# A graph-attention layer on one core: row scores a sixth of a chunk earlier, mask matmuls of 250 columns, and weighted sums turned by VectorE and gathered by on-chip DMAs

## The chip, the cores and the metric

The kernel runs on one core of a Trainium2 chip. The metric is the device time of one execution in microseconds (us). Before the change it was 4821.7 us, the median of three runs (4816.09 to 4822.11).

## The reference

For each of 8 graphs with 3000 nodes and 64 features, four attention heads of width 16 are computed under a 0/1 adjacency matrix; then come a bias, a relu, the residual and a layer norm:

```
x: (8, 3000, 64), adj: (8, 3000, 3000), all float32; H=4 heads, OUT=ATT=16
feats  = einsum('bnf,hfo->bhno', x, kernel)
scores = einsum('hbnd,hbdm->hbnm', x@attention_kernel, x@attention_kernel_2)
masked = leaky_relu(adj*scores, 0.2) / sqrt(16), and -1e9 where adj == 0
attn   = softmax(masked, axis=-1) * (adj != 0)
y      = relu(einsum('bhnm,bhmo->bhno', attn, feats) + bias)
out    = layernorm(x + concat_heads(y), eps=1e-5)      # no scale, no shift
```

## The kernel before

The program is written engine by engine; semaphores order the engines, and the order inside each engine is the order of the code. Each graph is cut into 6 chunks of 500 query nodes (SPAN), so there are 48 chunks in all. A chunk's 500 queries are four blocks of 125 (BLOCKS, ROWS). For each chunk the kernel walks over 24 tiles of 125 key nodes (t = 0 to 23).

**What one tile does.** The scores stand turned: keys on the partitions, queries along the columns. A PSUM buffer `tile_ps[half]` holds two heads, so a tile has two halves. TensorE computes the scores of a half (`tile_score`, L763, two matmuls of 500 columns), ScalarE makes the leaky relu in place (`leaky`, L500), TensorE adds the mask and a per-query shift in the same buffer (`tile_mask`, L774, eight matmuls of 125 columns, one for each block and head: the stationary operand is a piece of `pen`, the moving one is `diag`, a diagonal with three extra rows that carry the shift), ScalarE takes the exponential into `probs` (`exps`, L508), and TensorE multiplies with the values (`weigh`, L794, float32, four heads side by side in the array), adding up over the 24 tiles in `sums_ps`. `weigh` of a tile is issued in the next tile's turn. The value matrix has a column of ones, which gives the softmax denominators.

**What must be known before a chunk's masks.** The shift is each query's masked row maximum. So for each chunk TensorE also computes 96 row scores (`row_score`, L744, one matmul of 500 columns: 4 blocks x 4 heads x 6 groups of 500 keys) into a ring of three PSUM buffers (`row_ps`, RING), and VectorE adds the mask and takes the maximum of each (`row_masked_max`, L570). They are computed one chunk ahead and spread over the tiles by written-out counts (`NEXT_ROWS`, and `STEP_ROWS` in chunks that also prepare the next graph): 2 in tile 0, 4 or 5 in the others, none in tile 23. Then VectorE gathers the maxima (`row_maxima`, L580), TensorE turns them (`turn_maxima`, L753, in tile 23), VectorE splits the shift into three bf16 parts (`make_shift`, L588 to L602), and SP's queue moves these into the three rows of `diag` with three small DMAs (`move_shift`, L302). The first mask of the next chunk waits for these DMAs (L770).

**Masks.** GpSimd turns loaded adjacency rows into `pen` (`penalty`, L408; 8 for each chunk, half a block each). `pen` has two sides of four blocks; a chunk's masks overwrite those of two chunks earlier, and wait until that one's last mask matmul is over.

**A chunk's end.** ScalarE copies `sums_ps` to SBUF (`copy_sums`, L516), TensorE turns it by four transposes (`turn_sums`, L806, in tile 1 of the next chunk), VectorE divides by the denominators (`normalise`, L611 to L615), GpSimd adds bias and residual (`residual`, L416 to L422, after six of the next chunk's eight penalties), VectorE takes the statistics (`statistics`, L624, in tile 8), GpSimd normalises (`normalised`, L428 to L437), SP stores.

**Preparing the next graph.** In chunks 0, 1 and 2 of each graph but the last, three "visits" compute its queries, keys and values (VISITS: in tiles 2, 6 and 10). They use the same ring. At the program's start the first graph is prepared, and chunk 0's 96 row scores run with nothing beside them.

**SP's queue**, in order, for each chunk: queries, six adjacency loads (`load_adj`, each waits until the penalty two before it is made), store, x, parts and keys of the next graph, the first two adjacency loads of the next chunk, `move_shift`.

Of the kernel before, what the change touches and what calls it, by code (L numbers as in the profile page):

```python
# [16 lines left out]
WIDE = 128  # L17
PAD = N + 8
# [7 lines left out]
NEXT_ROWS = (2,) + (4, 4, 4, 5) * 5 + (4, 5) + (0,)  # L26

STEP_ROWS = (2,) + (4, 4, 4, 5, 4, 4, 2) + (5, 4, 4, 5, 4) * 2 + (5, 4, 4, 5, 5) + (0,)


def gat_kernel(nc, x, adj, w_feat, w_self, w_other, bias, out):
# [13 lines left out]
    with ctx:  # L45
# [10 lines left out]
        bias_rows = sb("bias_rows", [ROWS, BLOCKS, HEADS * OUT])  # L56
        minus_half = sb("minus_half", [ROWS, BLOCKS])
# [5 lines left out]
        pen = sb("pen", [128, 2, BLOCKS, PAD], bf16)  # L63
        adj_in = sb("adj_in", [ROWS, 2, N // 2])
        probs = sb("probs", [128, 2, HEADS, SPAN])
# [8 lines left out]
        sums = sb("sums", [128, SPAN])  # L74

        x_in = sb("x_in", [ROWS, 2, BLOCKS, F])
        den = sb("den", [ROWS, 2, GROUPS])
        attended = sb("attended", [ROWS, 2, BLOCKS * F])
        pre = sb("pre", [ROWS, BLOCKS * F])
        pre2 = sb("pre2", [ROWS, 2, BLOCKS, F])  # L80
        bn = sb("bn", [ROWS, 2, BLOCKS, 6])
        moments = sb("moments", [ROWS, 2, BLOCKS, 2])
        spread = sb("spread", [ROWS, 2, 2, BLOCKS])
        y_out = sb("y_out", [ROWS, 2, BLOCKS, F])
# [10 lines left out]
        xT_first = probs[0:F, :, :, :].rearrange("p a h n -> p (a h n)")  # L95
# [39 lines left out]
        sums_copied = sem("sums_copied")  # L135
# [32 lines left out]
        def ring_order():  # L168
# [10 lines left out]
            for chunk in range(ALL_CHUNKS):  # L179
                for t in range(TILES):  # L180
                    for i in rows_in(chunk, t):
                        yield "row", chunk + 1, i
                    if t == 1 and chunk >= 1:
                        yield "final", chunk - 1, 0
# [8 lines left out]
            yield "final", ALL_CHUNKS - 1, 0  # L193
# [3 lines left out]
        def parts_of(b, s):  # L197
            return parts_first[:, s, :, :] if b == 0 else parts[:, s % 2, :, :]

# [10 lines left out]
        def penalties_before(chunk, r, half):  # L210
            return chunk * 2 * BLOCKS + (half * BLOCKS + r if chunk == 0 else 2 * r + half)

# [40 lines left out]
        def _(sp):  # L253
# [30 lines left out]
            def load_x(chunk):  # L284
                if chunk >= 2:
                    sp.wait_ge(out_step, (chunk - 2) * POOL_STEPS + 3)
                sp.dma_start(x_in[:, chunk % 2, :, :],
                             x_rows[chunk * SPAN:(chunk + 1) * SPAN, :].rearrange("(r p) f -> p r f", p=ROWS)
                             ).then_inc(x_loaded[chunk % 2], 16)

            def store_out(chunk):
                sp.wait_ge(out_step, (chunk + 1) * POOL_STEPS)
                sp.dma_start(out_rows[chunk * SPAN:(chunk + 1) * SPAN, :].rearrange("(r p) f -> p r f", p=ROWS),
                             y_out[:, chunk % 2, :, :]).then_inc(out_stored[chunk % 2], 16)
# [45 lines left out]
            for r in range(BLOCKS):  # L340
                sp.dma_start(bias_rows[:, r, :],
                             bias.rearrange("a b h o -> (a b) (h o)").broadcast_to([ROWS, HEADS * OUT])
                             ).then_inc(bias_loaded, 16)
            move_shift(0)
            for chunk in range(ALL_CHUNKS):
# [16 lines left out]
                if chunk + 2 < ALL_CHUNKS:  # L362
                    for i in range(2):
                        load_adj(sp, (chunk + 2) * 2 * BLOCKS + i)
                if chunk + 1 < ALL_CHUNKS:
                    for step in steps_in(chunk + 1):
                        load_step(*step)
                    move_shift(chunk + 1)
            store_out(ALL_CHUNKS - 1)
            for a in range(2):  # L370
                sp.wait_ge(out_stored[a], ALL_CHUNKS // 2 * 16)

        @block.gpsimd
        def _(pool):
# [10 lines left out]

            make_values(0, 0)
            pool.memset(pen[:, :, :, N:PAD], 0.0).then_inc(pads_made, 1)
# [11 lines left out]
            def penalty(i):  # L399
# [5 lines left out]
                if chunk >= 2:  # L405
                    pool.wait_ge(tile_masked, (chunk - 1) * TILES * 2)
                    pool.wait_ge(row_emptied, SLOT["row", chunk - 2, SLOTS - 1] + 1)
                pool.tensor_scalar(pen[0:ROWS, chunk % 2, r, half * (N // 2):(half + 1) * (N // 2)],  # L408
                                   adj_in[:, i % 2, :], -1.0, PENALTY, ALU.add, ALU.mult).then_inc(pen_ready, 1)

            def residual(chunk):
# [3 lines left out]
                pool.wait_ge(row_emptied, SLOT["final", chunk, 0] + 1)  # L415
                pool.tensor_tensor(pre[:, :], attended[:, j, :], bias_rows[:, :, :].rearrange("p r f -> p (r f)"),  # L416
# [4 lines left out]
                pool.wait_ge(x_loaded[j], (chunk // 2 + 1) * 16)  # L421
# [3 lines left out]
            def normalised(chunk):  # L425
# [8 lines left out]
                if chunk >= 2:  # L434
                    pool.wait_ge(out_stored[j], (chunk // 2) * 16)
# [6 lines left out]
            pool.memset(pen[96:128, 0, 0:2, 0:N], 1.0).then_inc(pads_made, 1)  # L442
# [436 lines left out]
```

## Time and profile before

| | before |
|---|---|
| time, median of 3 runs | 4821.7 us |
| time of the profiled execution | 4822.43 us |
| its span, first to last instruction | 4820.6 us |
| busy: TensorE, ScalarE, VectorE, GpSimd | 98%, 92%, 66%, 19% of the span |
| granted TensorE clock, mean | 0.998 |
| DMA moved | 382.29 MB |
| chain that ended last: TensorE's share | 88% |

The profile is one execution. A busy TensorE is not TensorE at its peak: matmuls are pipelined, so the time that one costs is read from the distance between the starts of neighbours in a timeline, not from its length.

### The profile page before, as it was taken

Reading aid. Unit: us, or ns where it says so; the run is one execution under the profiler, and the core shown is the slowest. Engines: PE = TensorE matmul, PEld = TensorE weight load, DVE = VectorE, ACT = ScalarE, POOL = GpSimd, SP = SyncE. Lnnn points to the kernel's source line nnn. Section 1 sums busy time; section 2 is a strip of 40 time slices with the busy share of each in tenths; the row PEclk is TensorE's granted clock in tenths of the full one; section 3 lists DMA queues with packets and bytes.
Section 4 is the critical chain, followed back from the end, with each engine's and each line's share of the span. In section 5 each row is a group of like instructions: output and inputs, shape, how many; then the busy total and the mean of one; then the engine's idle time right before and its main releaser. Section 6 shows DMA issues by size and latency. Waiting matters only on the chain.

```text
span 4820.6 us, 115412 instructions
## 1 busy us (share of the span) xinstructions
PE 4712.3 (98%) x46908; PEld 2279.1 (47%) x46908; DVE 3205.6 (66%) x10252; ACT 4412.6 (92%) x4689; POOL 936.1 (19%) x929
## 2 busy tenths in 40 slices
PE   7999999999999999999999999999999999999998
PEld 2444444444444444444444444444444444444443
DVE  6676667666666666666666666666666666666661
ACT  1999999999999999999999999999999999999998
POOL 3221122111221122111211121112211221112110
PEclk9999999999999999999999999999999999999999
DMA  6334232332332332324232252223422334223210
GB/s 144 90 77 92 59 95 73 87 83 77 83 87 66 85 98 68 81 64 109 74 83 66 70 119 73 68 66 94 95 74 67 85 87 98 58 73 84 73 41 3
DMA packets 197389, 382.29 MB, mean 79 GB/s; under 512 B 99192, under 2 KB 145272, under 8 KB 196856
## 3 DMA queue, kind: packets, MB, share of 16 engines
q1 hardware_dynamic: 193012, 365.87, 30.8%
q10 hardware_dynamic: 3844, 9.04, 0.8%
q8 instruction: 368, 6.03, 0.6%
q14 instruction: 165, 1.35, 0.1%
HBM read 346.59 MB, written 24.58 MB: 77 GB/s over the span
## 4 chain that ended last, share of the span: by engine, by line
PE 88%; DVE 5%; DMA 2%; ACT 2%; issue 1%; SPq 1%; ACTq 0%; POOL 0%; DVEq 0%; POOLq 0%
PE sums_ps L794 24%; PE tile L774 22%; PE tile L763 20%; PE row L744 19%; DVE unread L570 3%; DMA diag<-shift_parts_sb 2%; SPq L302 1%; ACT tile L500 1%; PE row L806 1%; ACT probs L508 1%; PE row L716 0%; PE row L724 0%; DVE shift_rest L597 0%; DVE shift_parts_sb L602 0%; DVE shift_rest L588 0%
## 5 line engine op out<-in xcount | busy, mean ns | idle before, releaser
L570 DVE CUSTOM_DVE_ANT_0 unread<-row,pen 125x500 bf16<-125x500 f32 x4608 | 2925.1, 676 | 1356.8 <-PE row L744 1353.4
L500 ACT ACTIVATE tile<-tile 125x1000 f32<-125x1000 f32 x2304 | 2178.0, 987 | 255.2 <-PE tile L763 191.6
L508 ACT ACTIVATE probs<-tile 125x1000 f32<-125x1000 f32 x2304 | 2224.3, 1003 | 136.3 <-PE tile L774 30.5
L774 PEld LDWEIGHTS tile<-diag,pen 128*128 128x128 bf16 x18432 | 1126.5, 98 | 764.7 <-ACT tile L500 459.0
L774 PE MATMUL tile<-diag,pen 128*128 128x125 bf16 x18432 | 1426.3, 219 | 29.1 <-DMA diag<-shift_parts_sb 24.1
L794 PE MATMUL sums_ps<-probs,v_sb 125*32 125x250 f32 x18432 | 1450.2, 386 | 0.7 <-ACT probs L508 0.7
L763 PE MATMUL tile<-q_sb,k_sb 128*128 128x500 bf16 x4608 | 1357.0, 377 | 18.1 <-ACT probs L508 17.5
L744 PE MATMUL row<-k_sb,q_sb 128*128 128x500 bf16 x4608 | 1349.3, 378 | 0.5
L408 POOL TENSOR_SCALAR pen<-adj_in 125x1500 bf16<-125x1500 f32 x384 | 553.1, 1440 | 3189.2 <-PE tile L774 2466.6
L763 PEld LDWEIGHTS tile<-q_sb,k_sb 128*128 128x128 bf16 x4608 | 356.5, 98 | 723.4 <-ACT probs L508 357.8
L794 PEld LDWEIGHTS sums_ps<-probs,v_sb 125*32 125x32 f32 x18432 | 363.1, 108 | 597.6 <-issue 460.0
L744 PEld LDWEIGHTS row<-k_sb,q_sb 128*128 128x128 bf16 x4608 | 406.0, 98 | 318.5 <-DVE block_max L570 44.2
L570 DVE DVE_READ_ACCUMULATOR2_ANT block_max<- 125x1 f32 x4608 | 383.6, 83 | 0.0
L437 POOL TENSOR_SCALAR y_out<-pre,moments,spread 125x64 f32<-125x64 f32 x192 | 108.5, 582 | 5.2
L428 POOL TENSOR_SCALAR spread<-moments 125x4 f32<-125x4 f32 x48 | 10.8, 226 | 507.7 <-DVE moments L627 507.7
L611 DVE TENSOR_SCALAR den<-row 125x16 f32<-125x16 f32 x48 | 8.4, 175 | 116.8 <-PE row L806 116.8
L416 POOL TENSOR_TENSOR pre<-attended,bias_rows 125x256 f32<-125x256 f32 x48 | 34.9, 728 | 145.5 <-DVE attended L615 141.8
L431 POOL TENSOR_TENSOR spread<-spread,minus_half 125x4 f32<-125x4 f32 x48 | 49.8, 1037 | 4.0
L397 POOL TENSOR_TENSOR parts<-rest,parts 128x500 bf16<-128x500 f32 x42 | 47.7, 1135 | 3.5
L419 POOL TENSOR_SCALAR pre<-pre 125x256 f32<-125x256 f32 x48 | 41.1, 857 | 4.2
L546 DVE CAST parts<-row 128x500 bf16<-128x500 f32 x42 | 28.3, 674 | 20.3 <-PE row L716 20.3
L753 PE MATMUL row<-ident,row_max 125*16 125x125 f32 x48 | 12.9, 269 | 27.6 <-DVE row_max L580 27.6
(55 smaller groups left out, 575.5 us busy)
## 6 DMA issues: line engine op xcount, KB each, us to landing
adj_in<-in_adj SPq DMA_DIRECT2D x374, 656.2 KB
adj_in<-in_adj SPq DMA_DIRECT2D x374, 76.2 KB
k_sb<-qk_parts SPq DMA_DIRECT2D x224, 93.8 KB, 4.9
q_sb<-qk_parts SPq DMA_DIRECT2D x96, 187.5 KB, 3.4
qk_parts<-parts SPq DMA_DIRECT2D x126, 125.0 KB
adj_in<-in_adj ACTq DMA_DIRECT2D x10, 656.2 KB
q_sb<-qk_parts SPq DMA_DIRECT2D x48, 125.0 KB, 3.8
x_in<-in_x SPq DMA_DIRECT2D x48, 125.0 KB
```

What stands on the lines that cost most here:

```text
L302: sp.dma_start(diag[ROWS + k:ROWS + k + 1, a, :, :, :].rearrange("k r h p -> k (r h) p"), shift_parts[:, a, k, :]).then_inc(shift_loaded[a ...
L408: pool.tensor_scalar(pen[0:ROWS, chunk % 2, r, half * (N // 2):(half + 1) * (N // 2)], adj_in[:, i % 2, :], -1.0, PENALTY, ALU.add, ALU.mu ...
L431: pool.tensor_tensor(spread[:, j, 1, :], spread[:, j, 0, :], minus_half[:, :], ALU.pow).then_inc(out_step, 1)
L437: pool.tensor_scalar(y_out[:, j, r, :], pre2[:, j, r, :], moments[:, j, r, 0:1], spread[:, j, 1, r:r + 1], ALU.subtract, ALU.mult).then_in ...
L500: act.activation(tile_ps[t % 2][0:ROWS, :, 0:SPAN], tile_ps[t % 2][0:ROWS, :, 0:SPAN], ACT.Prelu, scale=1.0 / SLOPE, alpha=SLOPE).then_inc ...
L508: act.activation(probs[0:ROWS, quad % 2, 2 * half:2 * half + 2, :], tile_ps[t % 2][0:ROWS, :, 0:SPAN], ACT.Exp, scale=SLOPE / ATT ** 0.5). ...
L570: dve.tensor_tensor_reduce(out=unread[:, n % RING, :], in0=row_ps[n % RING][0:ROWS, 0:SPAN], in1=pen[0:ROWS, chunk % 2, r, g * SPAN:(g + 1 ...
L744: pe.matmul(row_ps[n % RING][:, 0:SPAN], q_sb[:, chunk % 3, h, r * ROWS:r * ROWS + WIDE], k_sb[:, b % 2, h, g * SPAN:(g + 1) * SPAN], star ...
L763: last = pe.matmul(tile_ps[half][:, e, 0:SPAN], k_sb[:, b % 2, h, t * ROWS:t * ROWS + WIDE], q_sb[:, chunk % 3, h, 0:SPAN], start=True, st ...
L774: last = pe.matmul(tile_ps[half][:, e, r * ROWS:(r + 1) * ROWS], pen[:, chunk % 2, r, t * ROWS:t * ROWS + WIDE], diag[:, chunk % 2, r, 2 * ...
L794: last = pe.matmul(sums_ps[VW * h:VW * h + VW, cols], v_sb[:, b % 2, h, t, :], probs[0:ROWS, quad % 2, h, cols], start=(t == 0 and half == 0),
L806: last = pe.transpose(row_ps[n % RING][0:ROWS, r * 128:(r + 1) * 128], sums[:, r * ROWS:(r + 1) * ROWS], ident[:, :])
```

## The change

Four things are changed together.

1. Row scores stand 16 further in front: a chunk's tiles compute the last 80 of the next chunk and the first 16 of the one after it, four in each of the 24 tiles (in chunks with visits 2, 5, 5 in tiles 7 to 9). `pen` becomes nine slots, used round robin. The maxima are turned and the shift is made and sent in tile 21 (TURN) in place of tile 23.
2. `tile_ps` holds its columns as block, head, query (before: head, block, query). So the four mask matmuls of a half have 250 columns (before: eight of 125), and a score matmul of 500 columns becomes two of 250, each of which writes two stretches of 125. `probs` has the same order, and `weigh` reads two stretches of 125.
3. The weighted sums are turned by one VectorE transpose in squares of 32 from PSUM into `turned` (before: a ScalarE copy and four TensorE transposes). VectorE divides there, and 16 DMAs on SP's queue bring the pieces (32 partitions, four runs of 64 bytes) to the right partitions of `attended`. They stand after the first two of SP's six adjacency loads. The output's rows are now laid in blocks of 128, so x and out move with two DMAs each.
4. At the start GpSimd makes all six splits before it makes the third penalty; before, it made the third and the fourth between the splits. The memset that fills the ones rows of `pen` covers five slots (before four).

```diff
+AHEAD = 16
+PEN_SLOTS = 2 * BLOCKS + 1
+TURN = 21
+ROWS_EACH = (4,) * 24
+ROWS_STEPS = (4,) * 7 + (2, 5, 5) + (4,) * 14
+ROWS_START = (4,) * 4 + (5,) * 3 + (2,) + (5,) * 15 + (4,)
...
         def rows_in(chunk, t):
-            if chunk + 1 == ALL_CHUNKS:
-                return range(0)
-            counts = STEP_ROWS if steps_in(chunk) else NEXT_ROWS
-            return range(sum(counts[:t]), sum(counts[:t + 1]))
+            counts = ROWS_START if chunk == 0 else ROWS_STEPS if steps_in(chunk) else ROWS_EACH
+            base = (chunk + 1) * SLOTS + (AHEAD if chunk > 0 else 0)
+            first, last = base + sum(counts[:t]), base + sum(counts[:t + 1])
+            return [divmod(n, SLOTS) for n in range(first, min(last, ALL_CHUNKS * SLOTS))]
...
+            def move_attended(chunk):
+                j = chunk % 2
+                sp.wait_ge(divided_ready, chunk + 1)
+                if chunk >= 2:
+                    sp.wait_ge(out_step, (chunk - 2) * POOL_STEPS + 1)
+                for h in range(HEADS):
+                    from_head = divided[32 * h:32 * h + 32, :, :].rearrange("n (r q) o -> n q r o", q=4)
+                    for q in range(4):
+                        sp.dma_start(attended[32 * q:32 * q + 32, j, :, h * OUT:(h + 1) * OUT], from_head[:, q, :, :]
+                                     ).then_inc(attended_moved[j], 16)
...
-                if chunk + 1 < ALL_CHUNKS:
-                    for i in range(2, 2 * BLOCKS):
-                        load_adj(sp, (chunk + 1) * 2 * BLOCKS + i)
+                loads = [i for i in penalties_in(chunk)[0 if chunk == 0 else 2:] if i >= 2 * BLOCKS + 2]
+                for i in loads[:2]:
+                    load_adj(sp, i)
+                if chunk >= 1:
+                    move_attended(chunk - 1)
+                for i in loads[2:]:
+                    load_adj(sp, i)
...
             for s in range(STEPS):
                 split(0, s)
-                if s in (1, 3):
-                    penalty(2 + s // 2)
-            for i in range(4, 2 * BLOCKS):
+            for i in range(2, 2 * BLOCKS):
                 penalty(i)
...
-            def copy_sums(chunk):
-                act.wait_ge(weighted, (chunk + 1) * TILES)
-                if chunk >= 1:
-                    act.wait_ge(row_filled, SLOT["final", chunk - 1, 0] + 1)
-                act.activation(sums[:, :], sums_ps[:, 0:SPAN], ACT.Copy).then_inc(sums_copied, 1)
...
+            def turn_sums(chunk):
+                dve.wait_ge(weighted, (chunk + 1) * TILES)
+                if chunk >= 1:
+                    dve.wait_ge(divided_ready, chunk)
+                dve.transpose(turned[:, :, :].rearrange("p g c -> p (g c)"), sums_ps[:, :]).then_inc(sums_turned, 1)
...
                 for t in range(TILES):
-                    for i in rows_in(chunk, t):
-                        row_masked_max(chunk + 1, i)
-                        if i == SLOTS - 1:
+                    if t == 1 and chunk >= 1:
+                        turn_sums(chunk - 1)
+                    for row in rows_in(chunk, t):
+                        row_masked_max(*row)
+                        if row == (chunk + 1, SLOTS - 1):
                             row_maxima(chunk + 1)
...
                 for e in range(2):
                     h = 2 * half + e
-                    last = pe.matmul(tile_ps[half][:, e, 0:SPAN], k_sb[:, b % 2, h, t * ROWS:t * ROWS + WIDE],
-                                     q_sb[:, chunk % 3, h, 0:SPAN], start=True, stop=True)
+                    for k in range(2):
+                        last = pe.matmul(
+                            tile_ps[half][:, k, 0:SPAN].rearrange("p (j e n) -> p j e n", j=2, e=2)[:, :, e, :],
+                            k_sb[:, b % 2, h, t * ROWS:t * ROWS + WIDE],
+                            q_sb[:, chunk % 3, h, k * HALF:(k + 1) * HALF].rearrange("p (j n) -> p j n", j=2),
+                            start=(e == 0), stop=True, skip_group_check=True)
...
                 for r in range(BLOCKS):
-                    for e in range(2):
-                        last = pe.matmul(tile_ps[half][:, e, r * ROWS:(r + 1) * ROWS],
-                                         pen[:, chunk % 2, r, t * ROWS:t * ROWS + WIDE],
-                                         diag[:, chunk % 2, r, 2 * half + e, :], start=False, stop=True,
-                                         skip_group_check=True)
+                    last = pe.matmul(tile_ps[half][:, r // 2, r % 2 * HALF:(r % 2 + 1) * HALF],
+                                     pen[:, pen_slot(chunk, r), t * ROWS:t * ROWS + WIDE],
+                                     diag[:, chunk % 2, r, 2 * half:2 * half + 2, :].rearrange("p e n -> p (e n)"),
+                                     start=False, stop=True, skip_group_check=True)
...
                 if t == 0 and chunk >= 1:
-                    pe.wait_ge(sums_copied, chunk)
+                    pe.wait_ge(sums_turned, chunk)
...
                     tile_score(chunk, t, 0)
                     shared = len(steps_in(chunk)) > 0 and t == VISITS["Q"] + 1
-                    for i in rows[0:2] if t > 0 and not shared else []:
-                        row_score(chunk + 1, i)
-                    if t == TILES - 1 and chunk + 1 < ALL_CHUNKS:
-                        turn_maxima(chunk + 1)
+                    for row in rows[0:2] if not shared else []:
+                        row_score(*row)
                     tile_score(chunk, t, 1)
...
-                    if t == 1 and chunk >= 1:
-                        turn_sums(chunk - 1)
+                    if t == TURN and chunk + 1 < ALL_CHUNKS:
+                        turn_maxima(chunk + 1)
```

## Rows read from the trace of the kernel before

**Rows 1.** Part 1 of the page: busy time, share of the span, instructions
```profile
PE 4712.3 (98%) x46908; PEld 2279.1 (47%) x46908; DVE 3205.6 (66%) x10252; ACT 4412.6 (92%) x4689; POOL 936.1 (19%) x929
```
**Rows 2.** Timeline, TensorE, one tile: start, length, engine, line, operation, tiles, shape, count
```profile
1866.26 0.63 PE L794 MATMUL sums_ps<-probs,v_sb 125*32 125x250 f32 x8
1866.83 0.62 PE L774 MATMUL tile<-diag,pen 128*128 128x125 bf16 x8
1867.29 0.58 PE L744 MATMUL row<-k_sb,q_sb 128*128 128x500 bf16 x2
1867.71 0.61 PE L774 MATMUL tile<-diag,pen 128*128 128x125 bf16 x8
...
1870.18 0.63 PE L794 MATMUL sums_ps<-probs,v_sb 125*32 125x250 f32 x8
```
**Rows 3.** Timeline, ScalarE, last chunk (no row scores)
```profile
4761.82 1.90 ACT L500 ACTIVATE tile<-tile 125x1000 f32<-125x1000 f32 x2
...
4765.52 1.90 ACT L500 ACTIVATE tile<-tile 125x1000 f32<-125x1000 f32 x2
```
**Rows 4.** Chain in order of time, longest pieces, at chunk starts: start, length, what
```profile
109.73 1.85 DMA diag<-shift_parts_sb
210.26 2.01 DMA diag<-shift_parts_sb
...
2174.98 1.89 SPq L302
...
3157.08 1.86 DMA diag<-shift_parts_sb
3256.35 1.84 DMA diag<-shift_parts_sb
...
4039.56 1.85 DMA diag<-shift_parts_sb
4136.06 1.83 DMA diag<-shift_parts_sb
...
4715.86 1.84 DMA diag<-shift_parts_sb
```
**Rows 5.** Timeline, TensorE, from one chunk to the next; in brackets idle time, releaser
```profile
1874.09 0.27 PE L753 MATMUL row<-ident,row_max 125*16 125x125 f32 x1 [0.55 <-DVE row_max L580]
...
1879.30 0.62 PE L774 MATMUL tile<-diag,pen 128*128 128x125 bf16 x8 [0.25 <-DMA diag<-shift_parts_sb]
```
**Rows 6.** Timeline, VectorE, first and last of the shift's six steps
```profile
1874.39 0.28 DVE L588 TENSOR_SCALAR shift_rest<-row 16x125 f32<-16x125 f32 x1 [0.60 <-PE row L753]
...
1875.89 0.28 DVE L602 TENSOR_TENSOR shift_parts_sb<-shift_rest,shift_parts_sb 16x125 bf16<-16x125 f32 x1
```
**Rows 7.** Timeline, ScalarE, program end
```profile
4807.52 0.59 ACT L516 ACTIVATE sums<-sums_ps 128x500 f32<-128x500 f32 x1 [1.17 <-PE sums_ps L794]
```
**Rows 8.** Groups of instructions: shape, count, busy us, mean ns, idle before
```profile
L538 DVE COPY xT<-row 128x500 f32<-128x500 f32 x21 | 14.3, 679 | 10.8 <-PE row L689 10.8
```
**Rows 9.** Timeline, VectorE, the chunk of Rows 12: division and statistics
```profile
2380.48 0.42 DVE L615 TENSOR_TENSOR attended<-row,den 125x256 f32<-125x256 f32 x1
...
2408.12 0.60 DVE L624 BATCH_NORM_STATS2 bn<-pre 125x6 f32<-125x64 f32 x4
```
**Rows 10.** Timeline, VectorE, last row score of the tile in Rows 2
```profile
1868.30 0.68 DVE L570 CUSTOM_DVE_ANT_0 unread<-row,pen 125x500 bf16<-125x500 f32 x1
```
**Rows 11.** Timeline, SP's queue, the loads of one graph's keys
```profile
453.49 16.97 SPq L249 DMA_DIRECT2D k_sb<-qk_parts  x32
```
**Rows 12.** Timeline, GpSimd, a chunk's first penalties and its residual
```profile
2370.61 2.96 POOL L408 TENSOR_SCALAR pen<-adj_in 125x1500 bf16<-125x1500 f32 x2 [54.18 <-PE tile L774]
2380.17 1.44 POOL L408 TENSOR_SCALAR pen<-adj_in 125x1500 bf16<-125x1500 f32 x1 [6.60 <-DMA adj_in<-in_adj]
...
2393.32 0.72 POOL L422 TENSOR_TENSOR pre<-pre,x_in 125x256 f32<-125x256 f32 x1
```
**Rows 13.** Timeline, VectorE, program start
```profile
38.02 0.68 DVE L550 TENSOR_TENSOR rest<-row,k_sb 128x500 f32<-128x500 f32 x1 [10.43 <-POOL k_sb L397]
```

More of the change, by code:

```diff
@@ L134, in gat_kernel @@
         weighted = sem("weighted")
-        sums_copied = sem("sums_copied")
+        sums_turned = sem("sums_turned")
+        sums_cleared = sem("sums_cleared")
+        divided_ready = sem("divided_ready")
+        attended_moved = [sem(f"attended_moved{a}") for a in range(2)]
+        x_cleared = sem("x_cleared")
         den_step = sem("den_step")
@@ L198, in parts_of, with nodes_of @@
             return parts_first[:, s, :, :] if b == 0 else parts[:, s % 2, :, :]
+        def nodes_of(buffer, rows, chunk):
+            first, last = chunk * SPAN, (chunk + 1) * SPAN
+            return ((buffer[:, 0:3, :], rows[first:last - LAST, :].rearrange("(r p) f -> p r f", p=LANES)),
+                    (buffer[0:LAST, 3, :], rows[last - LAST:last, :]))
         def alone(engine, semaphore, value):
@@ L211, in penalties_before, with penalties_in @@
             return chunk * 2 * BLOCKS + (half * BLOCKS + r if chunk == 0 else 2 * r + half)
+        def penalties_in(chunk):
+            first = (chunk + 1) * 2 * BLOCKS + (2 if chunk > 0 else 0)
+            return range(first, min((chunk + 2) * 2 * BLOCKS + 2, ALL_CHUNKS * 2 * BLOCKS))
         def load_adj(engine, i):
@@ L361, in _ @@
                         load_k(sp, b + 1, h)
-                if chunk + 2 < ALL_CHUNKS:
-                    for i in range(2):
-                        load_adj(sp, (chunk + 2) * 2 * BLOCKS + i)
+                if chunk + 1 < ALL_CHUNKS:
+                    for i in penalties_in(chunk + 1)[0:2]:
+                        load_adj(sp, i)
                 if chunk + 1 < ALL_CHUNKS:
@@ L404, in penalty @@
                     pool.wait_ge(ones_made, 1)
[L405 to L408, printed above, removed]
+                old = (chunk * BLOCKS + r - PEN_SLOTS) // BLOCKS
+                if old >= 0:
+                    pool.wait_ge(tile_masked, (old + 1) * TILES * 2)
+                    pool.wait_ge(row_emptied, SLOT["row", old, SLOTS - 1] + 1)
+                pool.tensor_scalar(pen[0:ROWS, pen_slot(chunk, r), half * (N // 2):(half + 1) * (N // 2)],
                                    adj_in[:, i % 2, :], -1.0, PENALTY, ALU.add, ALU.mult).then_inc(pen_ready, 1)
@@ L434, in normalised @@
                 if chunk >= 2:
[L435 removed]
+                    pool.wait_ge(out_stored[j], (chunk // 2) * 32)
                 for r in range(BLOCKS):
@@ L461, in _ @@
             pool.wait_ge(pads_made, 5)
-            pool.memset(pen[96:128, 1, :, 0:N], 1.0).then_inc(pads_made, 1)
+            pool.memset(pen[96:128, BLOCKS:PEN_SLOTS, 0:N], 1.0).then_inc(pads_made, 1)
             pool.wait_ge(pads_made, 6)
             for chunk in range(ALL_CHUNKS):
-                for r in range(BLOCKS):
-                    if chunk + 1 < ALL_CHUNKS:
-                        penalty(((chunk + 1) * BLOCKS + r) * 2)
-                        penalty(((chunk + 1) * BLOCKS + r) * 2 + 1)
-                    if r == 2 and chunk >= 1:
-                        residual(chunk - 1)
+                made = penalties_in(chunk)
+                for i in made[:6]:
+                    penalty(i)
+                if chunk >= 1:
+                    residual(chunk - 1)
+                for i in made[6:]:
+                    penalty(i)
                 if chunk >= 1:
@@ L524, in _ @@
                     exps(2 * quad + 1)
-                    if t == 0 and chunk >= 1:
-                        copy_sums(chunk - 1)
-            copy_sums(ALL_CHUNKS - 1)
         @block.vector
@@ L651, in _ @@
                         statistics(chunk - 1)
-                    if t == TILES - 1 and chunk + 1 < ALL_CHUNKS:
+                    if t == TURN and chunk + 1 < ALL_CHUNKS:
                         make_shift(chunk + 1)
@@ L794, in weigh @@
                     last = pe.matmul(sums_ps[VW * h:VW * h + VW, cols], v_sb[:, b % 2, h, t, :],
-                                     probs[0:ROWS, quad % 2, h, cols], start=(t == 0 and half == 0),
+                                     probs[0:ROWS, quad % 2, h // 2, 2 * half:2 * half + 2, h % 2, :], start=(t == 0 and half == 0),
                                      stop=(t == TILES - 1), tile_position=(0, VW * h), skip_group_check=True)
@@ L798, in weigh @@
                     last.then_inc(weighted, 1)
-            def turn_sums(chunk):
-                n = SLOT["final", chunk, 0]
-                alone(pe, sums_copied, chunk + 1)
-                if n >= RING:
-                    alone(pe, row_emptied, n - RING + 1)
-                for r in range(BLOCKS):
-                    last = pe.transpose(row_ps[n % RING][0:ROWS, r * 128:(r + 1) * 128],
-                                        sums[:, r * ROWS:(r + 1) * ROWS], ident[:, :])
-                last.then_inc(row_filled, 1)
             visit_nodes(0, 0)
@@ L838, in _ @@
                     tile_mask(chunk, t, 0)
-                    for i in rows[2:] if t > 0 and not shared else rows:
-                        row_score(chunk + 1, i)
+                    for row in rows[2:] if not shared else rows:
+                        row_score(*row)
                     tile_mask(chunk, t, 1)
@@ L843, in _ @@
                         weigh(*before, 1)
-                    if t == 1 and chunk >= 1:
-                        turn_sums(chunk - 1)
+                    if t == TURN and chunk + 1 < ALL_CHUNKS:
+                        turn_maxima(chunk + 1)
                     if steps_in(chunk):
```

103 lines of the change are left out of this document (53 added, 50 removed).

## The prediction

> **What bounds the kernel now.** I read the page's busy times first: TensorE 98%, ScalarE 92%, VectorE 66%, GpSimd 19% [rows 1]. Two engines are near full, and since a busy TensorE is a modelled figure, the timeline has to say which one binds. In mid-chunk one tile takes 3.92 us from weigh to weigh (1866.26 to 1870.18), and TensorE's starts follow each other with no gap [rows 2]. In the last chunk, where no row scores are left, ScalarE's two leaky relus come back after 3.70 us (4761.82 to 4765.52) [rows 3]. So 3.70 us is ScalarE's floor for a tile, TensorE needs 3.92 us with four row scores, and TensorE binds by 0.22 us. Whatever shortens TensorE's tile by less than 0.22 us should come out in full, 1152 times over. The chain in order of time then gives the chunk's period: 96.50 us without visits (4039.56 to 4136.06) and 99.27 us with them (3157.08 to 3256.35) [rows 4]. 24 tiles of 3.92 us are 94.08 us, so 2.4 us of a plain chunk's period are boundary. At the boundary the reader sees TensorE idle for the row maxima (0.55 us) and for the shift's DMA (0.25 us) [rows 5]; the rest is that tile 23 has no row scores and runs at ScalarE's pace, and the turn of the sums.
>
> **Part 1: row scores in front, shift in tile 21.** Four row scores in every tile keep TensorE at 3.92 us throughout. The last row of a chunk's maximum is computed in tile 19, two tiles before it is turned, and the DMAs have two tiles (7.8 us) for what takes 1.85 us [rows 4] after VectorE's six steps of 1.78 us (1874.39 to 1876.17) [rows 6]; so both idle times go. What stays is the turn of the maxima, up to 0.27 us [rows 5]. A plain chunk becomes 94.08 + 0.3 = 94.4 us, 2.1 us less; a chunk with visits keeps its surplus of 2.77 us and loses the same 2.1. Chunks 1 to 45 are 20 with visits and 25 without: 45 x 2.1 = 95 us. Chunk 46 computes only 80 row scores: 20 x 3.92 + 4 x 3.70 + 0.3 = 93.5 us, 3 us less. Chunk 0 computes 112 in place of 96: 16 more at 0.21 us (two take 0.42 us [rows 2]), less the 2.1, +1 us. Some chunks start late, since SP is late with the shift (1.89 us at 2174.98): the 47 periods from 109.73 to 4715.86 are 4606.1 us, of which chunk 0's 100.5 (to 210.26), 20 x 99.27 and 26 x 96.50 explain all but 11 us [rows 4]. Two tiles of slack remove them: -11 us. Behind the moved turn stand, on VectorE, the four rows of tile 22: 1.78 us of shift and four rows at 0.6 us are 4.2 us in a 3.92 us tile. The ring of three gives that back within two tiles; I take nothing, with up to 0.5 us a chunk (+24 us) as the other bound.
>
> **Part 2: 250 columns.** Eight masks take 0.46 us before a row score follows (1866.83 to 1867.29), 58 ns each; two row scores take 0.42 us, 210 ns each [rows 2]. At full clock, 2.4 GHz, which the page grants nearly throughout, 125 columns are 52.1 ns and 500 are 208.3, so the short ones pay 5.9 ns each above their columns and the long ones 1.7. A tile had 16 masks and 4 scores, 16 x 58 + 4 x 210 = 1768 ns; it gets 16 matmuls of 250. No row shows one. Bounds: half of a 500, 105 ns, gives 1680 ns (-88); twice a 125, 116 ns, gives 1856 ns (+88). Between them I take a surcharge halfway on a scale of doublings, 3.3 ns on 104.2, so 107.5 ns and 1720 ns: -48 ns a tile. 28 tiles (the last chunk and four of chunk 46) run at ScalarE's pace and gain nothing; 1124 x 48 ns = -54 us, with bounds of -99 and +99 us. That the score writes two stretches of 125, and weigh reads two, no row prices; I count it within the upper bound. ScalarE's reads and writes keep their shape.
>
> The rule that speaks against this edit is in the Trainium skill, "TensorE: Matmul & The Clock Gate", section "Back-to-back issue gap": a matmul costs its columns at 2.4 GHz and about 2.5 ns more, however many columns. By it the eight fewer masks save 20 ns a tile and the four more scores cost 10, together -11 us and not -54, and the whole comes out near 4708 us. The row of the 500 agrees (210 against 210.8); that of the 125 doesn't (58 against 54.6), and the old price is taken from the row.
>
> **Part 3: the sums.** ScalarE loses the copy, 0.59 us a chunk [rows 7], which is within its slack. VectorE gains the transpose of 128 x 512 from PSUM; no row shows one. The nearest is a copy of 128 x 500 from PSUM, 679 ns [rows 8]; bounds: 0.42 us, the cheapest VectorE row of that end of the chunk [rows 9], and 1.4 us, twice the copy. I take 0.7. VectorE ends a tile's last row at 1868.98 [rows 10], and the next tile's first weigh, which must now wait for the transpose, starts at 1870.18 [rows 2]: 1.2 us of cover, so 0.7 us costs nothing and 1.4 us costs 0.2 us a chunk (+9 us). The next rows queue behind the transpose on VectorE; four rows and the transpose are 3.1 us of a 3.92 us tile.
>
> On SP, 16 DMAs stand between the loads. 32 key DMAs are issued in 16.97 us, 0.53 us each [rows 11]; at 0.6 us they hold the queue for 9.6 us. Take a chunk from its first penalty (2370.61). The third ends 11.0 us later, and the load behind it is issued then; the residual ends at 23.4 us (2394.04) [rows 12]; the division ends at 10.3 us and the statistics start at 37.5 us [rows 9]. Now that load is issued after the 16: 10.3 + 9.6 = 19.9 us, 8.9 us later, and the residual ends at 32.3 us. The statistics come some 2.5 us earlier, at 35. The cover of 14.1 us shrinks to 2.7, and the cost is nothing. If it is gone, VectorE stands at the statistics with the rows of tile 9 behind it, the ring fills, and TensorE stops.
>
> **Start and end.** At the start VectorE waits 10.43 us for a split [rows 13] that stands behind a penalty whose load is late. That goes; late next are the other loads and keys, and a memset on GpSimd that grows by a quarter. Bounds -10 and +3; I take -5. At the end 16 issues (9.6), a landing (1.85) and the transpose (0.7) replace the copy (0.59) and TensorE's turn: +10 us, bounds +5 and +14.
>
> **Sum**, against the profiled execution's own 4822.4 us (span 4820.6; the median of the runs shown is 4821.7): -95 - 3 + 1 - 11 - 54 - 5 + 10 = -157, so 4665 us.
>
> **Rivals.**
> (a) *The SP queue becomes the bound; slower.* For it: each of the 16 DMAs is 128 runs of 64 bytes, and no row shows an issue of that kind. Place: the statistics in tile 8. It decides from 16 issues longer than 12.3 us (0.77 us each), and the kernel is slower than before when a chunk loses more than the 157/47 = 3.3 us it gains, from 0.98 us each. At 1.2 us each: 47 x (19.2 - 12.3) = +324, 4990 us. Against it: 0.53 us each [rows 11]. 9%. [...] The 32 key DMAs in 16.97 us show issues that don't wait for each other.
> (b) *250 columns cost what they save.* At 110.5 ns the tile is unchanged: 4822 - 103 = 4719 us; at 116 ns 4818 us, no change. For it: the split writes that no row prices. Against: the surcharge falls from 125 to 500 columns. 22%.
> (c) *The boundary's wait only moves*: to the transpose or to the ring behind the shift in tile 22. All 45 x 2.1 us come back: 4760 us. Against: 1.2 us of cover. 8%.
> (d) *More than forecast*: 105 ns (-45 us more) and -10 at the start: 4615 us. 11%.
>
> **How the numbers follow.** Forecast (4635 to 4700) 50%, rivals 9, 22, 8 and 11%. The range leaves out (a) and the far ends of (b) and (c): 4610 to 4750. What the runs can tell from no change is 0.2%, some 10 us: 4812 to 4831. Faster: all but (a), part of which stays under 4812, and the end of (b): 89%; same 3%; slower 8%.
>
> **What would show it.** In the changed profile: a plain tile of 3.87 us; 107 ns between mask starts; chunk starts about 93 us apart; no idle time of the first mask for the shift's DMA; VectorE's statistics with no wait for the residual; the transpose near 0.7 us. Wrong if masks stand 111 ns apart or more, if the weigh of tile 0 waits for the transpose, or if the statistics wait for GpSimd.

## The result, and the profile after

The changed kernel takes 4696.0 us (median of 4 runs, 4695.22 to 4696.54) against 4821.0 us for the kernel before on the same chip (4 runs, 4816.09 to 4822.11): ratio 0.974, interval 0.973 to 0.976, 125 us less. The forecast was 4665 us, range 4610 to 4750: the sign and the range held, and 32 of the 157 us didn't come. The profiled execution took 4695.5 us (span 4693.7). Of the runs told of below, one execution of `before_ahead` (4811.48 us) and one of `not_ahead` (12550.23 us) ran at a lower granted clock (0.949 and 0.358) and are left out of the medians and ranges.

Part 1 of its page answers [rows 1]: TensorE 71 us less, ScalarE 44 us less, VectorE 38 us more.
```profile
PE 4641.4 (99%) x42108; PEld 2476.7 (53%) x42108; DVE 3243.8 (69%) x10301; ACT 4368.1 (93%) x4641; POOL 939.0 (20%) x930
```
TensorE's timeline around the turn of the maxima and the end of a chunk (start, length, engine, line, operation, tiles, shape, count; idle time in brackets where there is any):
```profile
1721.59 0.28 PE L797 MATMUL row<-ident,row_max 125*16 125x125 f32 x1
1721.70 0.60 PE L808 MATMUL tile<-q_sb,k_sb 128*128 128x250 bf16 x4
...
1723.09 0.63 PE L839 MATMUL sums_ps<-probs,v_sb 125*32 125x250 f32 x8
...
1727.04 0.63 PE L839 MATMUL sums_ps<-probs,v_sb 125*32 125x250 f32 x8
1727.61 0.60 PE L821 MATMUL tile<-diag,pen 128*128 128x250 bf16 x4
1728.05 0.58 PE L788 MATMUL row<-k_sb,q_sb 128*128 128x500 bf16 x2
1728.47 0.59 PE L821 MATMUL tile<-diag,pen 128*128 128x250 bf16 x4
1728.99 0.63 PE L839 MATMUL sums_ps<-probs,v_sb 125*32 125x250 f32 x8
1729.55 0.61 PE L808 MATMUL tile<-q_sb,k_sb 128*128 128x250 bf16 x4
1730.00 0.59 PE L788 MATMUL row<-k_sb,q_sb 128*128 128x500 bf16 x2
...
1730.95 0.63 PE L839 MATMUL sums_ps<-probs,v_sb 125*32 125x250 f32 x8
1731.52 0.60 PE L821 MATMUL tile<-diag,pen 128*128 128x250 bf16 x4
...
1734.86 0.63 PE L839 MATMUL sums_ps<-probs,v_sb 125*32 125x250 f32 x8
```
No row has a bracket. The waits of [rows 5] at the turn (0.55 us) and at the first mask of the next chunk (1731.52; it was 0.25 us) are gone, and the turn itself costs 0.11 us. The tile is 3.91 us (1727.04 to 1730.95), where 3.87 was forecast and [rows 2] have 3.92. The one before it, behind the turn, is 0.04 us longer (1723.09 to 1727.04). Four masks take 0.44 us before a row score, where eight took 0.46; four scores of 250 columns take 0.45 us before one (1729.55 to 1730.00).

VectorE's timeline shows the new transpose at the end of two chunks, with a plain chunk between them:
```profile
1639.64 0.72 DVE L643 STREAM_TRANSPOSE turned<-sums_ps 128x512 f32<-128x512 f32 x1
...
1733.59 0.72 DVE L643 STREAM_TRANSPOSE turned<-sums_ps 128x512 f32<-128x512 f32 x1
```
A plain chunk's period is 93.95 us (96.50 in [rows 4]). The transpose takes 0.72 us (forecast 0.7) and ends at 1734.31; the weigh that waits for it starts at 1734.86 without idle time.

The chain in order of time, of which these pieces recur in chunks with visits, gives their period:
```profile
1279.47 1.04 PE row L760 x4
...
1376.16 1.04 PE row L760 x4
```
96.69 us, where [rows 4] have 99.27. No chunk starts late any more: in the trace the 45 distances between the first 46 transposes are 20 of 96.7 us and 25 of 93.9.

The sums' new way, in one chunk: SP's queue, GpSimd, VectorE.
```profile
1644.47 11.09 SPq L330 DMA_DIRECT2D attended<-divided  x16
```
```profile
1635.26 2.97 POOL L452 TENSOR_SCALAR pen<-adj_in 125x1500 bf16<-125x1500 f32 x2 [52.59 <-DVE block_max L604]
...
1667.37 0.72 POOL L466 TENSOR_TENSOR pre<-pre,x_in 128x256 f32<-128x256 f32 x1
```
```profile
1670.88 0.60 DVE L661 BATCH_NORM_STATS2 bn<-pre 128x6 f32<-128x64 f32 x4
```
Sixteen issues take 11.09 us, 0.69 each (forecast 0.6, rival (a)'s limit 0.77). The residual ends at 1668.09, 32.8 us after the first penalty (forecast 32.3), and 2.8 us before the statistics (forecast 2.7; from 1.6 to 5.5 us over the chunks, but for the last two, whose statistics wait some 14 us for the residual with no row score left behind them). The cover held, narrowly.

At the end of the program (VectorE, SP, GpSimd):
```profile
4670.49 0.72 DVE L643 STREAM_TRANSPOSE turned<-sums_ps 128x512 f32<-128x512 f32 x1 [69.61 <-PE sums_ps L839]
```
```profile
4672.19 10.26 SPq L330 DMA_DIRECT2D attended<-divided  x16
```
```profile
4683.72 0.72 POOL L460 TENSOR_TENSOR pre<-attended,bias_rows 128x256 f32<-128x256 f32 x1 [79.03 <-DMA attended<-divided]
```
From the transpose to the end of the span are 23.2 us; from the copy of [rows 7] it was 13.1. That is 10.1 us more (forecast +10).

### The profile page after: what moved, and what is told of

Its sections match the earlier page's. It is cut to its first block, busy times and chain, and to the rows that moved or that the text cites. A ratio compares the mean times of both kernels' runs of the same rounds, so it can differ in the third digit from the quotient of the medians.

```text
span 4693.7 us, 106628 instructions
## 1 busy us (share of the span) xinstructions
PE 4641.4 (99%) x42108; PEld 2476.7 (53%) x42108; DVE 3243.8 (69%) x10301; ACT 4368.1 (93%) x4641; POOL 939.0 (20%) x930
## 4 chain that ended last, share of the span: by engine, by line
PE 95%; ACT 2%; SPq 1%; DVE 1%; issue 1%; DMA 0%; POOL 0%; ACTq 0%; POOLq 0%; DVEq 0%
PE sums_ps L839 27%; PE tile L808 23%; PE tile L821 23%; PE row L788 20%; ACT tile L543 1%; SPq L256 1%; ACT probs L551 1%; DVE unread L604 1%; PE row L760 0%; PE row L768 0%; PE row L733 0%; PE row L797 0%; SPq L330 0%; DMA w_v<-in_L_gnn_kernel 0%; DMA k_sb<-k_sb 0%
## 5 line engine op out<-in xcount | busy, mean ns | idle before, releaser
L808 PE MATMUL tile<-q_sb,k_sb 128*128 128x250 bf16 x9216 | 1387.5, 274 | 5.0 <-ACT probs L551 4.4
L821 PE MATMUL tile<-diag,pen 128*128 128x250 bf16 x9216 | 1371.3, 270 | 7.3 <-DMA diag<-shift_parts_sb 2.4
L821 PEld LDWEIGHTS tile<-diag,pen 128*128 128x128 bf16 x9216 | 801.2, 97 | 778.7 <-ACT tile L543 466.4
L808 PEld LDWEIGHTS tile<-q_sb,k_sb 128*128 128x128 bf16 x9216 | 815.9, 98 | 748.8 <-ACT probs L551 429.4
L788 PEld LDWEIGHTS row<-k_sb,q_sb 128*128 128x128 bf16 x4608 | 451.2, 98 | 117.8 <-DVE block_max L604 61.5
L481 POOL TENSOR_SCALAR y_out<-pre,moments,spread 128x64 f32<-128x64 f32 x192 | 108.5, 581 | 5.2
L643 DVE STREAM_TRANSPOSE turned<-sums_ps 128x512 f32<-128x512 f32 x48 | 34.4, 717 | 78.8 <-PE sums_ps L839 78.8
L460 POOL TENSOR_TENSOR pre<-attended,bias_rows 128x256 f32<-128x256 f32 x48 | 34.9, 727 | 153.0 <-DMA attended<-divided 149.3
L475 POOL TENSOR_TENSOR spread<-spread,minus_half 128x4 f32<-128x4 f32 x48 | 49.8, 1037 | 4.0
L463 POOL TENSOR_SCALAR pre<-pre 128x256 f32<-128x256 f32 x48 | 41.1, 857 | 4.2
```

The source lines that it names most:

```text
L475: pool.tensor_tensor(spread[:, j, 1, :], spread[:, j, 0, :], minus_half[:, :], ALU.pow).then_inc(out_step, 1)
L481: pool.tensor_scalar(y_out[:, j, r, :], pre2[:, j, r, :], moments[:, j, r, 0:1], spread[:, j, 1, r:r + 1], ALU.subtract, ALU.mult).then_in ...
L788: pe.matmul(row_ps[n % RING][:, 0:SPAN], q_sb[:, chunk % 3, h, r * ROWS:r * ROWS + WIDE], k_sb[:, b % 2, h, g * SPAN:(g + 1) * SPAN], star ...
L808: last = pe.matmul(tile_ps[half][:, k, 0:SPAN].rearrange("p (j e n) -> p j e n", j=2, e=2)[:, :, e, :], k_sb[:, b % 2, h, t * ROWS:t * ROW ...
L821: last = pe.matmul(tile_ps[half][:, r // 2, r % 2 * HALF:(r % 2 + 1) * HALF], pen[:, pen_slot(chunk, r), t * ROWS:t * ROWS + WIDE], diag[: ...
```

## The experiments

Theory after the first profile: waits and tail came as forecast, and only the gain of the new tile was mis-sized. The rival: some of edits 1, 3 and 4 gave less than forecast, and the tile gave more than its row shows. All times are medians of several executions unless one is named; each kernel ran beside the kernel before, which took 4817 to 4818 us there (4821 beside the changed kernel).

**The tile alone, from both sides.** `after_old_tile` is the changed kernel with the old order of columns:
```
-                    for k in range(2):
-                        last = pe.matmul(
-                            tile_ps[half][:, k, 0:SPAN].rearrange("p (j e n) -> p j e n", j=2, e=2)[:, :, e, :],
...
+                    last = pe.matmul(tile_ps[half][:, e, 0:SPAN], k_sb[:, b % 2, h, t * ROWS:t * ROWS + WIDE],
...
-                    last = pe.matmul(tile_ps[half][:, r // 2, r % 2 * HALF:(r % 2 + 1) * HALF],
...
+                    for e in range(2):
+                        last = pe.matmul(tile_ps[half][:, e, r * ROWS:(r + 1) * ROWS],
...
```
`probs`, the exponential and `weigh` follow the old order too.

> The changed kernel with the tile's old layout: scores of 500 columns, masks of 125, probs in head order. Theory (the tile edit was mis-sized, the rest came as forecast): in mid-chunk the changed kernel's trace shows a mask group 25 ns shorter, a score group 11 ns longer, two rows 5 ns longer and a weigh 2.5 ns longer, each twice a tile, so the edit is worth 13 ns x 1124 = 15 us, and this run takes 4711 us (4704 to 4718) with a tile of 3.92 us. Rival 1 (a matmul of 250 columns costs 107.5 ns everywhere, as forecast, and the missing 31 us were lost elsewhere): 4750 us. Rival 2 (the split costs more than the masks save): 4696 us or less.

`before_new_tile` is the kernel before with the same edit the other way round, and nothing else.

> The kernel before with the tile edit alone (250 columns). Theory: -13 ns a tile, about -15 us, 4806 us (4800 to 4813). Rival 1 (-48 ns a tile): 4767 us. Rival 2: 4821 us or more.

Measured: 4711.3 us (4711.05 to 4711.65; ratio 0.978, 0.977 to 0.979) and 4799.4 us (4798.64 to 4799.84; ratio 0.996, 0.995 to 0.998). The new tile is worth 15 us in the changed kernel and 18 in the old one, about a third of the 54 forecast or less. The second came out below its expected range, by less than its interval. TensorE's timeline of `after_old_tile`:
```profile
2602.77 0.62 PE L818 MATMUL tile<-diag,pen 128*128 128x125 bf16 x8
2603.23 0.58 PE L788 MATMUL row<-k_sb,q_sb 128*128 128x500 bf16 x2
2603.66 0.61 PE L818 MATMUL tile<-diag,pen 128*128 128x125 bf16 x8
2604.20 0.63 PE L836 MATMUL sums_ps<-probs,v_sb 125*32 125x250 f32 x8
```
The same eight masks take 0.46 us ahead of a row score and 0.54 ahead of weigh (2603.66 to 2604.20): 0.08 us come with the change from full-array matmuls to weigh, and fewer masks don't remove it (0.44 and 0.52 us in the changed kernel, 1728.47 to 1728.99).

**The two stretches.** `straight` writes each score and reads each weigh in one stretch of 250 (what it leaves out: the columns are then in the wrong order for the heads):
```
-                            tile_ps[half][:, k, 0:SPAN].rearrange("p (j e n) -> p j e n", j=2, e=2)[:, :, e, :],
+                            tile_ps[half][:, k, e * HALF:(e + 1) * HALF],
...
```

> The changed kernel with straight stretches in place of two times 125: score matmuls write, and weigh reads, 250 neighbouring columns; counts and sizes stay. It leaves out the right order of the columns. Theory (what the score and weigh matmuls cost above the forecast is the broken stretch): score starts fall from 111.7 to about 107 ns apart and weigh's passes from 219 to 215 ns, -27 ns a tile, 4666 us (4660 to 4675). Rival (it is the number of matmuls and weight loads, not the stretch): starts as in the changed kernel, 4692 to 4700 us.

Measured 4682.7 us (4681.21 to 4684.77; ratio 0.972, 0.971 to 0.974): between the two expectations. Its timeline:
```profile
2604.53 0.63 PE L839 MATMUL sums_ps<-probs,v_sb 125*32 125x250 f32 x8
...
2608.43 0.63 PE L839 MATMUL sums_ps<-probs,v_sb 125*32 125x250 f32 x8
```
The tile is 3.90 us. By the mean over all plain tiles (four row scores, no wait, no visit) 13 ns go, 8 of them in the scores and the rest in row scores and weigh. So the two stretches cost 13 of the 34 ns by which scores, row scores and weigh got slower in the changed kernel; of the scores' 25 ns, 17 are left and go with their number.

**The row scores alone, from both sides.** `before_ahead` is the kernel before with edits 1 and 4 (its core):
```
+AHEAD = 16
+PEN_SLOTS = 2 * BLOCKS + 1
+TURN = 21
+ROWS_EACH = (4,) * 24
...
-                    if t == TILES - 1 and chunk + 1 < ALL_CHUNKS:
+                    if t == TURN and chunk + 1 < ALL_CHUNKS:
                         make_shift(chunk + 1)
...
```

> The kernel before with row scores in front, nine mask slots, the shift in tile 21 and the new order at the start; old tile, sums still copied by ScalarE and turned by TensorE. Theory: a plain chunk takes 24 x 3.92 + 0.14 (tiles 21 and 22) + 0.54 (four transposes of the sums) = 94.8 us in place of 96.5, so -1.7 x 45 - 11 (late starts) - 3 (chunk 46) + 2 (chunk 0) - 7 (start) = -96, 4725 us (4715 to 4735). Rival (the boundary was carried by the turn of the sums, edit 3): above 4780 us.

`not_ahead` is the changed kernel with edit 1 undone but for the nine slots of `pen`:
```
-AHEAD = 16
+AHEAD = 0
...
-TURN = 21
-ROWS_EACH = (4,) * 24
...
+TURN = 23
+ROWS_EACH = (2,) + (4, 4, 4, 5) * 5 + (4, 5) + (0,)
...
```

> The changed kernel with row scores and shift where they were (no rows two chunks ahead, counts of before, maxima turned in tile 23); tile of 250 columns and sums turned by VectorE stay. Theory: the boundary comes back without the transposes of the sums: 96.5 - 0.54 - 0.31 = 95.65 us for a plain chunk in place of 93.94, so +1.7 x 45 = +77, and up to +11 for late starts: 4773 to 4785 us. Rival (edit 3 carried it): below 4715 us.

Measured: 4731.6 us (4730.8 to 4734.1; ratio 0.982, 0.981 to 0.984) and 4777.0 us (4774.03 to 4781.81; ratio 0.992, 0.990 to 0.993), both as expected. `not_ahead_again` is the same kernel, run once more for its profile:

> The same kernel as not_ahead, once more for a usable profile: after, with the row scores started behind the scores again. Theory: each plain chunk loses 1.7 to 1.8 us at its start, with TensorE waiting for the row of maxima and for the sixth shift DMA before the first mask, and a time of 4773 to 4785; rival: the time goes elsewhere in the chunk, and the waits at the first mask stay under 0.5 us a chunk.

It took 4778.3 us. TensorE's timeline at its chunk start, and three of its groups of instructions (shape, count, busy us, mean ns, idle us and releaser):
```profile
1666.53 0.60 PE L821 MATMUL tile<-diag,pen 128*128 128x250 bf16 x4 [1.19 <-DMA diag<-shift_parts_sb]
1666.97 0.59 PE L788 MATMUL row<-k_sb,q_sb 128*128 128x500 bf16 x2
1667.40 0.59 PE L821 MATMUL tile<-diag,pen 128*128 128x250 bf16 x4
```
```profile
L808 PE MATMUL tile<-q_sb,k_sb 128*128 128x250 bf16 x9216 | 1389.9, 274 | 18.3 <-ACT probs L551 18.2
L821 PE MATMUL tile<-diag,pen 128*128 128x250 bf16 x9216 | 1372.9, 271 | 25.9 <-DMA diag<-shift_parts_sb 22.2
...
L797 PE MATMUL row<-ident,row_max 125*16 125x125 f32 x48 | 12.9, 269 | 28.2 <-DVE row_max L614 28.2
```
The two waits of [rows 5] are back: 22.2 and 28.2 us, 1.07 us for each of 47 chunks. The changed kernel's are 2.4 and 1.7 us in all. The remaining 0.6 us a chunk would be tiles with fewer row scores, which run at ScalarE's pace while others have five. The trace shows 0.3 us of it as scores' waits for ScalarE (18.2 us, in the changed kernel 4.4); the rest is argued, not shown.

So the whole divides, by runs: edits 1 and 4 take 4817 to 4732 us, edit 3 to 4711, edit 2 to 4696 (4693 by its own ratio). Each of these is uncertain by some 7 us (half the width of its interval).

**How much slack the shift needs.** `turn_23` changes one number in the changed kernel, TURN from 21 to 23.

> The changed kernel with the maxima turned and the shift made in tile 23 in place of 21; rows stay in front. Theory: from the turn to the masks 1.8 us of shift steps, 1.8 us of issue, 1.85 us of landing and some 0.4 us of handing over make 5.8 us, and the next tile covers 1.96 us of it up to its first mask; TensorE idles 2.5 to 3.9 us a chunk, 47 x 3 = +140 us, 4836 us (4800 to 4880), no better than before. Rival (an even spread of the rows carries the gain, the shift's wait is small): 4700 to 4720 us.

Measured 4993.4 us (4989.84 to 4997.23; ratio 1.037, 1.035 to 1.038): the sign was right, but the loss is 297 us where 140 were expected. TensorE at a chunk's start, its granted clock by stretch (length, busy time of each engine, PEclk, DMA share, GB/s), VectorE and GpSimd:
```profile
611.13 0.63 PE L839 MATMUL sums_ps<-probs,v_sb 125*32 125x250 f32 x8
616.13 0.72 PE L821 MATMUL tile<-diag,pen 128*128 128x250 bf16 x4 [4.36 <-DMA diag<-shift_parts_sb]
616.64 1.04 PE L788 MATMUL row<-k_sb,q_sb 128*128 128x500 bf16 x2
617.47 1.04 PE L821 MATMUL tile<-diag,pen 128*128 128x250 bf16 x4
```
```profile
616.00:620.00 4.00, 3.87 (x22) 1.82 (x23) 1.71 (x5) 2.01 (x2) 0.00 (x0) 0.57 1.01 230
620.00:624.00 4.00, 4.00 (x40) 2.19 (x37) 3.12 (x10) 3.65 (x4) 0.86 (x1) 1.00 1.01 261
```
```profile
610.26 0.28 DVE L625 TENSOR_TENSOR shift<-shift_rest,row 16x125 f32<-16x125 f32 x1
...
610.88 1.51 DVE L631 TENSOR_TENSOR shift_rest<-shift,shift_parts_sb 16x125 f32<-16x125 f32 x1
```
```profile
609.29 2.96 POOL L452 TENSOR_SCALAR pen<-adj_in 125x1500 bf16<-125x1500 f32 x2 [52.95 <-DVE block_max L604]
```
Two things were missing in the expectation. One step of the shift takes 1.51 us in place of 0.28: it starts while GpSimd makes a penalty, and ends 0.14 us after the second one (612.25). And after 4.36 us without work TensorE's granted clock is 0.57 in the next 4 us: two row scores take 0.83 us in place of 0.42, the 1.2 GHz level. The idle time of the first masks is 208 us over the program, 4.4 of the 6.3 us that a chunk loses; the other 1.9 us fit the matmuls at the lower level.

**The start.** `start_order` puts the third and fourth penalty between the splits again:
```
+                if s in (1, 3):
+                    penalty(2 + s // 2)
-            for i in range(2, 2 * BLOCKS):
+            for i in range(4, 2 * BLOCKS):
```

> The changed kernel with the old order at the start (third and fourth penalty between the splits). Theory: the first leaky relu comes at 100.5 us in the changed kernel and at 107.6 before; the order is the cause, so +7 us (+4 to +10), 4703 us. Rival: the start gained from something else: 4696 us.

Measured 4702.8 us (4702.30 to 4703.09; ratio 0.976, 0.975 to 0.978), 7 us more. VectorE's wait of [rows 13] is back:
```profile
38.49 0.68 DVE L586 TENSOR_TENSOR rest<-row,k_sb 128x500 f32<-128x500 f32 x1 [10.50 <-POOL k_sb L440]
```

**SP's queue (rival a).** `gather_32` issues each of the 16 gathering DMAs a second time, to a spare buffer in HBM:
```
-                for h in range(HEADS):
+                for there in (attended, spare):
+                    for h in range(HEADS):
...
```

> The changed kernel with 16 more DMAs of the same pieces on SP's queue in each chunk (to HBM), behind the 16 that gather; the residual waits for all 32. Theory (the cover forecast for the SP queue): 16 issues take 11.1 us and the residual now ends 1.6 to 5.5 us before the statistics, so with 22 us of issues it ends 6 to 10 us after them, VectorE stands still, and TensorE loses most of that: 47 x 6 to 9 us = +280 to +420 us, 4980 to 5120 us. Rival (the statistics' wait is absorbed by the ring and by VectorE's slack): under 4720 us.

Measured 4999.0 us (4995.18 to 5010.07; ratio 1.038, 1.037 to 1.040), as expected. VectorE and TensorE in one chunk:
```profile
1766.45 0.60 DVE L663 BATCH_NORM_STATS2 bn<-pre 128x6 f32<-128x64 f32 x4 [6.02 <-POOL pre L468]
```
```profile
1762.64 0.37 PE L790 MATMUL row<-k_sb,q_sb 128*128 128x500 bf16 x1
1768.09 0.60 PE L790 MATMUL row<-k_sb,q_sb 128*128 128x500 bf16 x1 [5.08 <-DVE block_max L606]
```
The rival's chain is real, link by link: the statistics wait for the residual, row maxima stand behind them, the ring fills, TensorE stops. TensorE's idle time there is 199 us of the 303 that are lost; the mean granted clock is 0.968, where the changed kernel has 0.997. At 16 issues the chain misses by 2.8 us in the chunk shown, by 1.6 at the least.

**The tail.** `two_queues` sends half of the last chunk's gather from ScalarE's queue.

> Changed against after: of the last chunk alone, the sixteen gathering DMAs are issued half by SyncE and half by ScalarE's queue, as both stand idle there; nothing else moves. Theory: the tail behind the last weighted sum is issue time (16 issues in 11.1 us on SyncE, the profile after), so eight a queue take half of it and the end comes 4 to 5 us earlier: 4690 to 4693 on a chip where after takes 4696. Rival: the landing of the transfers, not their issue, is what the residual waits for, or ScalarE issues more slowly than SyncE: then 4695 to 4698.

Measured 4692.1 us (4690.20 to 4692.51; ratio 0.974, 0.972 to 0.975). By the ratio it can't be told from the changed kernel; by its trace the tail shrank:
```profile
4673.84 5.10 SPq L285 DMA_DIRECT2D attended<-divided  x8
```
```profile
4673.84 5.43 ACTq L285 DMA_DIRECT2D attended<-divided  x8
```
```profile
4680.54 0.72 POOL L463 TENSOR_TENSOR pre<-attended,bias_rows 128x256 f32<-128x256 f32 x1 [73.54 <-DMA attended<-divided]
```
From the first issue to the residual are 6.70 us, where the changed kernel has 11.53: the 4 to 5 us of the theory.

## Why the prediction was right in sign and short in size

*What bounds the kernel.* Right. TensorE's tile bound before and after, and the boundary waits came off the time in full: 2.55 us of a plain chunk's period, of which the tile's gain is 0.33, and so 2.2 us for the forecast 2.1. The ring, which might have cost 0.5 us a chunk, costs the 0.04 us behind the turn.

*Part 1 with the start and the end.* Right: without the tile, the terms -95, -3, +1, -11, -5 and +10 sum to -103; `after_old_tile` has -106. The start gave 7 for 5, the tail +10.1 for +10.

*Part 3.* Right, though its margin was thin: 2.8 us of cover, and no wait for the transpose. That the residual ended within 0.5 us of the forecast was in part luck: the 16 issues started 1.1 us earlier than assumed (9.2 us behind the first penalty, forecast 10.3) and took 1.5 us longer. Rival (c) didn't occur.

*Part 2.* This is the step that failed: "so 107.5 ns and 1720 ns: -48 ns a tile" measured -14 ns (3.922 to 3.908 us, means over all plain tiles with four row scores from starts in the traces), which over 1124 tiles are 15 us and not 54. Of these 39 us the gains above the forecast at the boundaries (5 us) and the start (2) give back some 7: the missing 32 us. Term by term, ns a tile:

| | forecast | measured |
|---|---|---|
| 16 masks of 125 become 8 of 250 | -68 | -48 |
| 4 scores of 500 become 8 of 250 | +20 | +25 |
| row scores | 0 | +6 |
| weigh | 0 | +3 |

The masks fell short because of the old price, not the new one. The 58 ns were a mean over a whole group, 0.46 us over eight, taken for eight equal parts. In the trace the first mask of a group, behind weigh, takes 66 ns and the others 57; that first piece and the 0.08 us ahead of weigh belong to the change of matmul, not to the number of masks. One ns too much for each of 16 masks is most of the 20 that are missing. The new price was about right: inside a group the 250s start 106 to 109 ns apart (forecast 107.5), after a first gap of 118. So the prediction's sign of 107 ns between mask starts came true, and its tile of 3.87 us didn't. (The surcharge of 3.3 ns isn't halfway between 5.9 and 1.7, which is 3.8; inside a group 2 to 3 are measured.)

The scores stood so in the kernel before (TensorE, the tile of [rows 2]): two of 500 columns in 0.44 us before a row score, where four of 250 take 0.45.
```profile
1868.81 0.60 PE L763 MATMUL tile<-q_sb,k_sb 128*128 128x500 bf16 x2
1869.25 0.58 PE L744 MATMUL row<-k_sb,q_sb 128*128 128x500 bf16 x2
```
The row scores' and weigh's shares were counted "within the upper bound" and left at nothing; `straight` shows that weigh's 3 ns, part of the row scores' and 8 of the scores' 25 come from the two stretches. About half of the row scores' 6 ns is in `after_old_tile` as well, so it isn't the columns'; where it comes from stays open.

Rival (b), 4719 us, had the direction of the miss; its threshold of 110.5 ns was about what the masks cost with their first gap (439 ns for four, 110 each), and the time fell between it and the forecast. The rule of the Trainium skill, "TensorE: Matmul & The Clock Gate", section "Back-to-back issue gap", weighed in the prediction, gave -10 ns a tile and 4708 us; the measured -14 ns are nearer to it than to the forecast's -48. The Trainium skill gives that formula there for a matmul by itself. Inside a group the trace nearly agrees with its 106.7 ns for 250 columns (106 to 109), and its 54.6 for 125 are somewhat low (57 here).

## What to carry to other kernels

A price per instruction is taken from the distance of two neighbours inside a group, first and last apart; a group's mean holds its change of shape, which stays when the group gets shorter. A boundary wait on the engine that binds came off the time in full here, once the work behind it was moved far enough in front, and the slack to give it is that of the slow case (the same chain started two tiles later cost 6.3 us a chunk, where the wait in the kernel before had been 0.25). DMAs that stand between loads in a queue are priced by issue time, against the next wait downstream.

## What the hardware showed that was not expected

- A small VectorE step with two operands in SBUF waits for a GpSimd instruction that runs beside it: 1.51 us in place of 0.28 in `turn_23` (median over 48 chunks 1508 ns, smallest 278), while the same line takes 278 to 281 ns in the changed kernel, whose shift stands away from the penalties. In 44 of the 48 chunks of `turn_23` a penalty runs when the step starts, and the step ends 0.13 us after it; in the other four none runs, and it takes 0.28 us. The Trainium skill, "SBUF — State Buffer", section "SBUF: two separate sides", says that the two engines share a port pair which the first to come holds for its whole instruction, for a VectorE operation with two inputs in SBUF too. The trace agrees: the step at 610.26, beside a penalty too but with one operand in PSUM, takes its 0.28 us.
- A DMA wait can cost twice. After 4.36 us of idle time (`turn_23`) TensorE ran at the 1.2 GHz level for most of the next 4 us. After 1.19 us (`not_ahead_again`) two row scores still took 0.43 us. But the length of the last wait alone doesn't tell: at a late start of the kernel before, a wait of 1.59 us, with shorter ones just ahead of it, was followed by the lower level too (two row scores in 0.84 us, granted clock 0.59), so part of what the late starts cost was the clock.
```profile
2178.80 1.02 PE L774 MATMUL tile<-diag,pen 128*128 128x125 bf16 x8 [1.59 <-DMA diag<-shift_parts_sb]
2179.61 1.04 PE L744 MATMUL row<-k_sb,q_sb 128*128 128x500 bf16 x2
2180.45 1.05 PE L774 MATMUL tile<-diag,pen 128*128 128x125 bf16 x8
```
```profile
2178.00:2182.00 4.00, 3.20 (x26) 2.11 (x26) 1.28 (x4) 1.47 (x2) 0.00 (x0) 0.59 0.76 177
```
- The change from the full-array bf16 matmuls to weigh costs about 0.08 us (`after_old_tile`, 0.54 us against 0.46), and a score matmul that writes two stretches of 125 columns some 1 ns more than one that writes 250 in one piece (`straight`, 8 ns over eight).
